# A graph attention layer with an expert FFN: weight splits and value tiles in another order, b2 loaded later, and the router's matmuls by token groups

## The chip, the core and the metric

The kernel runs on one core of a Trainium2 chip. The core has TensorE (matrix products), VectorE, ScalarE, GpSimd and SyncE, each with a program of its own, linked by semaphores only, and DMA queues that move data between HBM and the on-chip memory. The metric is the device time of one launch in microseconds; the median of repeated runs counts.

## What is computed

96 tokens of 1024 values go through an attention layer over a graph and then through a feed-forward layer with 8 experts. The reference, cut to what matters (`ln` is the layer norm without weights; `mask` is built from 1536 edges and their types):

```python
h = ln(x)
q, k, v = h @ wq.T + bq, h @ wk.T + bk, h @ wv.T + bv
q2, k2, v2 = heads(q @ wiq.T + biq), heads(k @ wik.T + bik), heads(v @ wiv.T + biv)   # 16 heads of 64
attn = softmax(q2 @ k2.T / 8 + mask)
x1 = x + join(attn @ v2) @ wo.T + bo
xf = ln(x1)
logits = xf @ Wr + br                                # the router, 8 experts
weights = softmax(where(logits >= second_largest, logits, -inf))
out = x1 + sum_e weights[:, e] * (gelu(xf @ W1[e] + b1[e]) @ W2[e] + b2[e])
```

## The kernel before

**Weights.** All nine matrices are cut into 36 chunks of 1 MB ([128 x 4 x 512] fp32) and stream through `ring`, ten slots in the on-chip memory. SyncE issues them in the order of a table (L317): WQ 0 to 3, then WV, WK, WIQ and WIK mixed (chunks 4 to 19), WIV (20 to 23), WO (24 to 27), W1 (28 to 31), W2 (32 to 35). A slot is filled again when the chunk ten places earlier has been used.

**Two ways to multiply.** Most chunks are the stationary side of fp32 matmuls: `strips` (L772) loads 64 columns at a time, the first strip on columns 0 to 63 of the array and the second on columns 64 to 127, and streams the 96 tokens through. An fp32 matmul is two passes, and the trace counts passes. The chunks of WV, WIV and W2 (4, 8, 12, 16, 20 to 23, 32 to 35) are the moving side instead, and go through faster as fp32r: ScalarE copies a chunk to `w_hi` in that type (`split_hi`, L394), VectorE subtracts that from the chunk to make `w_lo` (`split_lo`, L597), and `split_chunk` (L835 to L837) multiplies hi x hi, hi x lo and lo x hi. Chunks 4 and 8 come early and are split in two halves each (`early_split_hi` L398 and L399, `early_split_lo` L603), with semaphores `early_hi` and `early_lo` for the first half and `hi_done` and `lo_done` for the second; `parts_of` says in which of four places a chunk's halves lie.

**The order.** Nothing schedules this at run time: each engine's program is written out by hand, in a row, and an engine that waits holds back all that stands behind it. The places that the change touches are these:

- ScalarE loads the small table `b2` three times into 24 rows of `b2_all` (L440) ahead of chunk 8's split, and copies it to `b2_stack` (L452); VectorE makes the rows' low parts from it (one subtraction over 24 x 1024). TensorE uses the result only near the end, in the sum of the experts.
- The values `v` come out of chunks 4, 8, 12 and 16 token by token. ScalarE scales each half by the norm's factor into `v2n_all` (`value_rows`, L403), TensorE transposes it (L890), VectorE adds the bias (`value_tiles`), ScalarE and VectorE split it (`value_hi`, and `value_lo` at L613), and chunks 20 to 23 use it. Half 1 needs chunk 16, and stands on ScalarE behind the splits of chunks 20 and 21.
- After chunk 27 VectorE adds x to the attention's result (the residual x1, L681, in four pieces), TensorE takes the mean of x1 (`stat<-q,mean_w`, since `x1` lies in the buffer of `q`), VectorE centres it (L691, into the buffer of `k`), ScalarE squares it (L476), VectorE sums the squares (L694), TensorE sums over the partitions (L1001, `x1_var_done`), and then multiplies the centred tokens by the router `Wr`.
- The router (L1003 to L1005): eight fp32 matmuls, one for each 128 of the 1024 values, with the 96 centred tokens as the stationary side and 8 columns of `wr` (a part of `cols_sb`) as the moving side. Its result goes to VectorE (`logits_done`), which finds the two best experts and makes the gates; W1's chunk 29 follows on TensorE, and the norm's factor is applied later.

Only these lines are needed in their own words:

```python
split_hi(20); split_hi(21); value_rows(1)          # ScalarE, in this order
split_lo(32); split_lo(33)                         # VectorE, ahead of the residual
last = nc.tensor.matmul(aux[0][0:N, 0:EXPERTS], x1c[:, kt], wr[:, kt], ...)   # TensorE, the router
```

Of the kernel before, what the change touches and what calls it, by code (L numbers as in the profile page):

```python
# [5 lines left out]
ALU = mybir.AluOpType  # L6
ACT = mybir.ActivationFunctionType
F32 = mybir.dt.float32
# [6 lines left out]
N = 96  # L15
D = 1024
KT = D // P
# [4 lines left out]
EXPERTS = 8  # L22
# [9 lines left out]
PER = 2  # L32
HALF = D // 2
KG = KT // 2
CPM = 4
CHUNKS = MATS * CPM
STRIP = P // 2
# [11 lines left out]
EARLY = (4, 8)  # L49
# [4 lines left out]
RING = 10  # L54
# [6 lines left out]
def gnn_ffn_kernel(nc, xT, x, weights, cols, edge_cols, edge_rows, type_weights, bo, b1, br, b2, out):  # L61
    ctx = ExitStack()
    with ctx:
# [29 lines left out]
        x1c = k  # L93
# [207 lines left out]
        def parts_of(c):  # L301
            return SPLIT.index(c) % PARTS

        def landed(engine, c):
            engine.wait_ge(w_landed[c % RING], 16 * (c // RING + 1))

# [75 lines left out]
        def _(act):  # L382
# [6 lines left out]
            def split_hi(c):  # L389
                landed(act, c)  # L390
                if SPLIT.index(c) >= PARTS:

                    act.wait_ge(chunk_done, SPLIT[SPLIT.index(c) - PARTS] + 1)
                act.copy(w_hi[:, parts_of(c)], ring[:, c % RING]).then_inc(hi_done, 1)  # L394

            def early_split_hi(c):
                landed(act, c)
                act.copy(w_hi[:, parts_of(c), 0:PER], ring[:, c % RING, 0:PER]).then_inc(early_hi, 1)  # L398
                act.copy(w_hi[:, parts_of(c), PER:], ring[:, c % RING, PER:]).then_inc(hi_done, 1)  # L399

            def value_rows(h):
                act.wait_ge(chunk_done, last_chunk_of(WV, h) + 1)
                act.activation(cut(nat, h), stat[0:N, :], ACT.Copy, scale=rstd_n[:, 0:1]).then_inc(v_nat, 1)  # L403

            def value_hi(i):
                act.wait_ge(v_ready, i + 1)
                act.copy(quad(v_hi, i), quad(v, i)).then_inc(v_hi_done, 1)

            def softmax_exp(g):
                act.wait_ge(prob_ready, g + 1)  # L410
                for i in range(4):
                    last = act.activation(prob[0:N, g, i], prob[0:N, g, i], ACT.Exp, bias=smax[:, g, i:i + 1],  # L412
                                          accum_out=ssum[:, g, i:i + 1])
                last.then_inc(exped, 1)
# [21 lines left out]
            for i in range(3):  # L436
                act.wait_ge(keys_done, i + 1)
                act.copy(keys[:, 512 * i:512 * (i + 1)], aux[i][:, :]).then_inc(keys_out, 1)
            for group in range(3):
                act.dma_start(b2_all[STACK_ROWS.start + EXPERTS * group:STACK_ROWS.start + EXPERTS * (group + 1), :], b2)\  # L440
                    .then_inc(b2_landed, 16)
            early_split_hi(8)
            act.wait_ge(rstd_n_ready, 1)
            value_rows(0)
# [3 lines left out]
            act.activation(tw[:, 2, :], tw[:, 1, :], ACT.Exp, scale=-1.0).then_inc(act_step, 1)  # L448
            act.wait_ge(act_step, 2)
            act.activation(tw[:, 3, :], tw[:, 2, :], ACT.Ln, bias=1.0).then_inc(tw_ready, 1)  # L450
            act.wait_ge(b2_landed, 48)
            act.copy(b2_stack, b2_sb).then_inc(b2_hi, 1)  # L452
            act.dma_start(br_sb[:, :], br.to_broadcast([N, EXPERTS])).then_inc(small_landed, 16)
            value_hi(0)
            split_hi(12)
            split_hi(16)
            split_hi(20)
            split_hi(21)
            value_rows(1)
            softmax_exp(0)  # L460
            softmax_exp(1)
            value_hi(1)
# [5 lines left out]
            v2n_copy(0)  # L468
            softmax_exp(3)
            probT_copy(2)  # L470
            probT_copy(3)
            v2n_copy(1)
            split_hi(32)
            split_hi(33)
            act.wait_ge(x1_centered, 4)
# [14 lines left out]
        def _(dve):  # L490
# [107 lines left out]
                                  ALU.subtract).then_inc(lo_done, 1)  # L598

            def early_split_lo(c):  # L600
                for made, done, part_ in ((early_hi, early_lo, slice(0, PER)), (hi_done, lo_done, slice(PER, KG))):
                    dve.wait_ge(made, (EARLY if made is early_hi else SPLIT).index(c) + 1)
                    dve.tensor_tensor(w_lo[:, parts_of(c), part_], ring[:, c % RING, part_],  # L603
                                      w_hi[:, parts_of(c), part_].bitcast(F32), ALU.subtract).then_inc(done, 1)

            def value_tiles(i):
                dve.wait_ge(vT_done, i + 1)
# [19 lines left out]
            for i in range(2):  # L627
# [16 lines left out]
            dve.wait_ge(low_rows_ready, 1)  # L644
            dve.wait_ge(b2_hi, 1)
            dve.scalar_tensor_tensor(b2_stack, b2_stack.bitcast(F32), low_rows[STACK_ROWS, :], b2_sb,
                                     ALU.mult, ALU.add).then_inc(b2_split, 1)
            evacuate(6)
            value_lo(0)
            split_lo(12)  # L650
# [3 lines left out]
            evacuate(9)  # L654
            split_lo(16)
            evacuate(10)
            split_lo(20)
            scores(0)
            scores(1)
            evacuate(11)  # L660
            split_lo(21)
            normalise(0)
            normalise(1)
            evacuate(12)
            value_tiles(1)
            value_lo(1)
            evacuate(13)
            split_lo(22)
            scores(2)
            scores(3)  # L670
# [2 lines left out]
            normalise(3)  # L673
            attention_sum(0)
            attention_sum(1)
            split_lo(32)
            split_lo(33)

            def residual(done, count, first, end, from_):
                dve.wait_ge(done, count)  # L680
# [9 lines left out]
            for i in range(4):  # L690
                dve.tensor_tensor(pair_of(x1c, i), pair_of(x1, i), of_token(stat[:, 0:N], PER), ALU.subtract)\  # L691
                    .then_inc(x1_centered, 1)
            dve.wait_ge(x1_squared, 1)
            dve.tensor_reduce(part[:, 0], x1_sq[:, :, :].rearrange("p t n -> p n t"), axis=AX_X, op=ALU.add)\  # L694
                .then_inc(x1_sums, 1)
# [72 lines left out]
        def _(pe):  # L768
# [53 lines left out]

            def split_chunk(c, hi, lo, to, first=0, end=HALF):
                m, kg, h = chunk_of(c)
                if c in EARLY:
                    pe.wait_ge(early_lo, EARLY.index(c) + 1)
                else:
                    pe.wait_ge(lo_done, SPLIT.index(c) + 1)
                out_ = to[0:N, first:end]
                for i in range(KG):  # L830
                    kt = KG * kg + i
                    if c in EARLY and i == PER:
                        pe.wait_ge(lo_done, SPLIT.index(c) + 1)
                    w_h, w_l = w_hi[:, parts_of(c), i, first:end], w_lo[:, parts_of(c), i, first:end]
                    nc.tensor.matmul(out_, hi[:, kt], w_h, start=(m != W2 and kt == 0), stop=False)  # L835
                    nc.tensor.matmul(out_, hi[:, kt], w_l, start=False, stop=False)  # L836
                    last = nc.tensor.matmul(out_, lo[:, kt], w_h, start=False, stop=(kt == KT - 1))  # L837
                last.then_inc(chunk_done, 1)
# [162 lines left out]
            nc.tensor.matmul(stat[0:N, 128:129], part[:, 0], mean_w[:, 0:1], start=True, stop=True)\  # L1001
                .then_inc(x1_var_done, 1)
            for kt in range(KT):  # L1003
                last = nc.tensor.matmul(aux[0][0:N, 0:EXPERTS], x1c[:, kt], wr[:, kt], start=(kt == 0), stop=(kt == KT - 1))
            last.then_inc(logits_done, 1)  # L1005
            quad_chunk(29, quad_places(w1_bank[0]), x1c, ready_x1)
            pe.wait_ge(x1_rdiag, 1)
# [76 lines left out]
```

## Time and profile before

| | us |
|---|---|
| median of 3 runs (133.34 to 133.6) | 133.56 |
| the profiled execution, by the same measure | 133.89 |
| its span in the trace | 132.1 |
| TensorE busy with matmuls | 120.9 (92%) |
| VectorE busy | 73.6 (56%) |
| ScalarE busy | 48.2 (36%) |

The span runs from the first instruction to the last event that the profiler saw; the profiled execution's own time holds 1.8 us more around it. The page cuts the span into 40 slices of 3.3 us; a digit is a busy share in tenths. A timeline row reads: start in us, length in us, engine, line, operation, result and inputs by the program's names, shape, count, and in brackets how long the engine had been idle and what ended that. `PEld` is TensorE's loading of stationary data, `ACT` is ScalarE, `DVE` is VectorE, and a `q` behind an engine's name is its queue of DMA issues.

### The profile page before, as it was taken

To read this page: it belongs to the slowest core of one execution; us is meant where nothing else is said; L and a number is where in the kernel's file an instruction comes from. 1 tells how busy PE (TensorE), PEld (TensorE's weight loads), DVE (VectorE), ACT (ScalarE), POOL (GpSimd) and SP (SyncE) were. 2 spreads that over 40 slices of the span, in tenths; PEclk is the share of its full clock that TensorE was granted. 3 is DMA by queue.
4 is the path that set the end of the run, shared out by engine and by line. 5 is a ranking of instruction groups with operands and counts; after the bars stand their busy time and mean duration, and the time that the engine had idled before them with its cause. 6 is when DMAs were issued, how large, how long until landed. Compare 5 with 4: busy or idle time off the path is not lost.

```text
span 132.1 us, 4254 instructions
## 1 busy us (share of the span) xinstructions
PE 120.9 (92%) x1920; PEld 102.9 (78%) x1920; DVE 73.6 (56%) x152; ACT 48.2 (36%) x83; POOL 17.2 (13%) x46
## 2 busy tenths in 40 slices
PE   6899987999999999998495999999959999999992
PEld 2489955898799889867394676799958999868881
DVE  0554939946357941803996797201873639667031
ACT  3040055005385005007985748044600713491000
POOL 7205079960000000000000000000000010000000
PEclk9999999999999999999999999999999999999999
DMA  4999999999999999999999999999930000000012
GB/s 129 401 419 423 414 429 415 274 404 420 412 424 410 422 419 417 424 417 419 419 424 414 419 424 419 419 419 315 350 151 5 5 0 5 0 0 5 0 37 82
DMA packets 6421, 39.00 MB, mean 295 GB/s; under 512 B 1210, under 2 KB 1674, under 8 KB 1796
## 3 DMA queue, kind: packets, MB, share of 16 engines
q1 hardware_dynamic: 6100, 38.49, 72.3%
q8 instruction: 15, 0.25, 0.7%
q10 hardware_dynamic: 304, 0.25, 0.7%
q14 instruction: 2, 0.02, 0.0%
HBM read 38.34 MB, written 0.39 MB: 293 GB/s over the span
## 4 chain that ended last, share of the span: by engine, by line
PE 42%; DMA 34%; DVE 13%; ACT 4%; SPq 3%; issue 2%; DVEq 0%
DMA ring<-weights 34%; PE acc L772 19%; DVE w_lo L597 5%; ACT w_hi L394 3%; PE stat L835 3%; PE aux L835 2%; PE aux L837 2%; PE stat L837 2%; PE aux L836 2%; PE stat L836 2%; DVE smax L585 2%; DVE prob L581 2%; PE stat L772 1%; SPq L317 1%; PE aux L984 1%
## 5 line engine op out<-in xcount | busy, mean ns | idle before, releaser
L772 PE MATMUL acc<-k,ring 128*64 128x96 f32 x704 | 30.8, 247 | 0.0
L772 PEld LDWEIGHTS acc<-k,ring 128*64 128x64 f32 x704 | 29.5, 137 | 1.2 <-issue 0.8
L597 DVE TENSOR_TENSOR w_lo<-ring,w_hi 128x2048 fp32r<-128x2048 f32 x10 | 22.9, 2287 | 9.1 <-ACT w_hi L394 9.1
L394 ACT CAST w_hi<-ring 128x2048 fp32r<-128x2048 f32 x10 | 18.9, 1899 | 20.6 <-DMA ring<-weights 20.6
L772 PE MATMUL acc<-q,ring 128*64 128x96 f32 x512 | 22.6, 247 | 0.0
L772 PEld LDWEIGHTS acc<-q,ring 128*64 128x64 f32 x512 | 21.5, 137 | 1.1 <-issue 0.8
L772 PE MATMUL acc<-xc,ring 128*64 128x96 f32 x256 | 11.4, 247 | 0.7 <-DVE xc L505 0.6
L374 POOL TENSOR_SCALAR hot<-scratch,ecol_f,code 128x96 bf16<-128x96 f32 x12 | 11.4, 967 | 3.7 <-DVE code L541 3.7
L772 PEld LDWEIGHTS acc<-xc,ring 128*64 128x64 f32 x256 | 10.7, 137 | 1.4 <-DMA ring<-weights 1.4
L379 POOL TENSOR_TENSOR rstd_n<-rscr_n,mhalf 96x1 f32<-96x1 f32 x1 | 0.6, 569 | 77.9 <-DVE rscr_n L697 77.9
L398 ACT CAST w_hi<-ring 128x1024 fp32r<-128x1024 f32 x2 | 2.1, 1046 | 17.6 <-DMA ring<-weights 17.6
L533 DVE TENSOR_TENSOR k<-acc,cols_sb 128x192 f32<-128x192 f32 (+1 forms) x6 | 2.5, 422 | 10.0 <-PE acc L772 10.0
L835 PE MATMUL stat<-w_hi,h_hi 128*96 128x512 f32 x16 | 6.6, 412 | 1.4 <-DVE w_lo L603 1.4
L412 ACT ACTIVATE prob<-prob,smax 96x96 f32<-96x96 f32 x16 | 5.8, 365 | 2.3 <-DVE smax L586 2.3
L603 DVE TENSOR_TENSOR w_lo<-ring,w_hi 128x1024 fp32r<-128x1024 f32 x4 | 4.9, 1264 | 3.1 <-ACT w_hi L398 3.1
L837 PE MATMUL stat<-w_hi,h_lo 128*96 128x512 f32 x16 | 6.3, 394 | 0.0
L836 PE MATMUL stat<-w_lo,h_hi 128*96 128x512 f32 x16 | 6.3, 392 | 0.0
L835 PE MATMUL aux<-w_hi,h_hi 128*96 128x512 f32 (+1 forms) x16 | 5.5, 343 | 0.0
L837 PE MATMUL aux<-w_hi,h_lo 128*96 128x512 f32 (+1 forms) x16 | 5.4, 337 | 0.0
L836 PE MATMUL aux<-w_lo,h_hi 128*96 128x512 f32 (+1 forms) x16 | 5.4, 336 | 0.0
L835 PEld LDWEIGHTS stat<-w_hi,h_hi 128*96 128x96 f32 x16 | 2.6, 161 | 3.1 <-issue 1.9
L618 DVE TENSOR_TENSOR k<-aux,cols_sb 128x384 f32<-128x384 f32 x2 | 1.1, 558 | 6.9 <-PE aux L943 6.9
(178 smaller groups left out, 172.2 us busy)
## 6 DMA issues: line engine op xcount, KB each, us to landing
ring<-weights SPq DMA_DIRECT2D x36, 1024.0 KB, 17.4
x_sb<-xT SPq DMA_DIRECT2D x1, 240.0 KB, 3.0
out<-v2n_all SPq DMA_DIRECT2D x1, 192.0 KB, 2.1
out<-v2n_all SPq DMA_DIRECT2D x2, 96.0 KB, 1.7
x_sb<-xT ACTq DMA_DIRECT2D x1, 144.0 KB, 3.2
b_all<-b ACTq DMA_DIRECT2D x3, 32.0 KB
cols_sb<-cols SPq DMA_DIRECT2D x1, 56.0 KB, 7.4
ecol<-edge_cols SPq DMA_DIRECT2D x1, 18.0 KB, 8.5
```

The lines of the kernel that those rows point to most:

```text
L374: last = pool.tensor_scalar(dst_hot[:, c], iota_f[:, :], ecol_f[:, 1, c:c + 1], code[:, c:c + 1], ALU.is_equal, ALU.mult)
L394: act.copy(w_hi[:, parts_of(c)], ring[:, c % RING]).then_inc(hi_done, 1)
L412: last = act.activation(prob[0:N, g, i], prob[0:N, g, i], ACT.Exp, bias=smax[:, g, i:i + 1], accum_out=ssum[:, g, i:i + 1])
L533: dve.tensor_tensor(to, from_, b, ALU.add).then_inc(evac, 1)
L581: dve.scalar_tensor_tensor(s, aux[g][0:N, 0:4 * N].rearrange("p (h n) -> p h n", h=4), SCALE, mask[:, :].unsqueeze(1).to_broadcast([N, 4, ...
L585: then(dve.tensor_reduce(smax[:, g], s, axis=AX_X, op=ALU.max))
L597: dve.tensor_tensor(w_lo[:, parts_of(c)], ring[:, c % RING], w_hi[:, parts_of(c)].bitcast(F32), ALU.subtract).then_inc(lo_done, 1)
L603: dve.tensor_tensor(w_lo[:, parts_of(c), part_], ring[:, c % RING, part_], w_hi[:, parts_of(c), part_].bitcast(F32), ALU.subtract).then_in ...
L772: last = nc.tensor.matmul(to[j:j + STRIP, first:first + N], w[:, j:j + STRIP], rhs, start=start, stop=stop)
L835: nc.tensor.matmul(out_, hi[:, kt], w_h, start=(m != W2 and kt == 0), stop=False)
L836: nc.tensor.matmul(out_, hi[:, kt], w_l, start=False, stop=False)
L837: last = nc.tensor.matmul(out_, lo[:, kt], w_h, start=False, stop=(kt == KT - 1))
```

## The change

Six pieces. Chunks 4 and 8 are split in quarters instead of halves, with three counts of `early_hi` and `early_lo` for each chunk, and TensorE waits before each quarter. The three loads of `b2`, its copy and its subtraction move from the first quarter of the program to a place behind the attention's values. `value_rows(1)` goes ahead of chunk 20's split on ScalarE, and `value_hi(1)` between the first two groups of the softmax. On VectorE the scores, `value_tiles(1)` and `value_lo(1)` go around chunk 20's lower part, and chunk 21's lower part behind `normalise(1)`. Chunk 33's lower part moves from ahead of the residual to behind the centring of x1. And each of the router's matmuls becomes two: tokens 0 to 63, whose result lies on partitions 0 to 63, and tokens 64 to 95, on partitions 64 to 95.

```diff
@@ early_split_hi (ScalarE), and the new early_count
+        def early_count(c, i):
+
+            return (KG - 1) * EARLY.index(c) + i + 1
...
             def early_split_hi(c):
                 landed(act, c)
-                act.copy(w_hi[:, parts_of(c), 0:PER], ring[:, c % RING, 0:PER]).then_inc(early_hi, 1)
-                act.copy(w_hi[:, parts_of(c), PER:], ring[:, c % RING, PER:]).then_inc(hi_done, 1)
+                for i in range(KG):
+                    act.copy(w_hi[:, parts_of(c), i], ring[:, c % RING, i])\
+                        .then_inc(hi_done if i == KG - 1 else early_hi, 1)
@@ ScalarE's program
-            for group in range(3):
-                act.dma_start(b2_all[STACK_ROWS.start + EXPERTS * group:STACK_ROWS.start + EXPERTS * (group + 1), :], b2)\
-                    .then_inc(b2_landed, 16)
...
             split_hi(16)
+            value_rows(1)
             split_hi(20)
...
             v2n_copy(0)
+            for group in range(3):
...
             v2n_copy(1)
+            act.wait_ge(b2_landed, 48)
+            act.copy(b2_stack, b2_sb).then_inc(b2_hi, 1)
             split_hi(32)
@@ early_split_lo and VectorE's program
-                for made, done, part_ in ((early_hi, early_lo, slice(0, PER)), (hi_done, lo_done, slice(PER, KG))):
...
+                for i in range(KG):
+                    last = i == KG - 1
+                    dve.wait_ge(*((hi_done, SPLIT.index(c) + 1) if last else (early_hi, early_count(c, i))))
+                    dve.tensor_tensor(w_lo[:, parts_of(c), i], ring[:, c % RING, i],
+                                      w_hi[:, parts_of(c), i].bitcast(F32), ALU.subtract)\
+                        .then_inc(lo_done if last else early_lo, 1)
...
+            value_tiles(1)
+            split_lo(20)
...
+            dve.scalar_tensor_tensor(b2_stack, b2_stack.bitcast(F32), low_rows[STACK_ROWS, :], b2_sb,
+                                     ALU.mult, ALU.add).then_inc(b2_split, 1)
             split_lo(32)
-            split_lo(33)
...
+            split_lo(33)
             dve.wait_ge(x1_squared, 1)
@@ split_chunk (TensorE)
-                    if c in EARLY and i == PER:
-                        pe.wait_ge(lo_done, SPLIT.index(c) + 1)
+                    if c in EARLY:
+                        pe.wait_ge(*((lo_done, SPLIT.index(c) + 1) if i == KG - 1 else (early_lo, early_count(c, i))))
@@ the router (TensorE)
             for kt in range(KT):
-                last = nc.tensor.matmul(aux[0][0:N, 0:EXPERTS], x1c[:, kt], wr[:, kt], start=(kt == 0), stop=(kt == KT - 1))
+                for rows in (slice(0, STRIP), slice(STRIP, N)):
+                    last = nc.tensor.matmul(aux[0][rows, 0:EXPERTS], x1c[:, kt, rows], wr[:, kt], start=(kt == 0),
+                                            stop=(kt == KT - 1))
             last.then_inc(logits_done, 1)
```

Three places of the engines' rows. First ScalarE at the values' second half: `v2n_all<-stat,rstd_n` is `value_rows(1)`, `v_hi` is `value_hi(1)`, and `w_hi<-ring` are the splits of chunks 12, 16, 20 and 21 in this order. Before:

```order
L407 CAST v_hi<-xc 128x384 [waits v_ready]
L394 CAST w_hi<-ring 128x2048 [waits w_landed2]
L394 CAST w_hi<-ring 128x2048 [waits w_landed6]
L394 CAST w_hi<-ring 128x2048 [waits chunk_done,w_landed0]
L394 CAST w_hi<-ring 128x2048 [waits chunk_done,w_landed1]
L403 ACTIVATE v2n_all<-stat,rstd_n 96x512 [waits chunk_done]
L412 ACT_TABLE_LOAD
L412 ACTIVATE prob,ssum<-prob,smax 96x96 [waits prob_ready]
```

and after:

```order
L412 CAST v_hi<-xc 128x384 [waits v_ready]
L398 CAST w_hi<-ring 128x2048 [waits w_landed2]
L398 CAST w_hi<-ring 128x2048 [waits w_landed6]
L408 ACTIVATE v2n_all<-stat,rstd_n 96x512 [waits chunk_done]
L398 CAST w_hi<-ring 128x2048 [waits chunk_done,w_landed0]
L417 ACT_TABLE_LOAD
L417 ACTIVATE prob,ssum<-prob,smax 96x96 [waits prob_ready]
L417 ACTIVATE prob,ssum<-prob,smax 96x96 x3
L412 CAST v_hi<-xc 128x384 [waits v_ready]
```

The value rows stand two splits earlier, ahead of chunk 20's, and chunk 21's split stands behind the values and the softmax.

Second, VectorE around the residual (`q2<-…,x_sb` is the residual, `k<-q2,stat` the centring, `part<-k2` the sum of squares, `w_lo<-ring` the lower parts of chunks 32 and 33). Before:

```order
L618 TENSOR_TENSOR k<-aux1,cols_sb 128x384 [waits heads_done]
L597 TENSOR_TENSOR w_lo<-ring,w_hi 128x2048 [waits hi_done] x2
L681 TENSOR_TENSOR q2<-acc0,x_sb 128x384 [waits chunk_done,xb_ready]
L681 TENSOR_TENSOR q2<-acc1,x_sb 128x192 [waits tile_done]
L681 TENSOR_TENSOR q2<-aux0,x_sb 128x96 [waits tile_done]
L681 TENSOR_TENSOR q2<-aux2,x_sb 128x96 [waits chunk_done]
L691 TENSOR_TENSOR k<-q2,stat 128x192 [waits x1_mean_done,x1_ready]
L691 TENSOR_TENSOR k<-q2,stat 128x192 x3
L694 TENSOR_REDUCE part<-k2 128x96 [waits x1_squared]
```

and after:

```order
L625 TENSOR_TENSOR k<-aux1,cols_sb 128x384 [waits heads_done]
L681 SCALAR_TENSOR_TENSOR b2_stack_all<-b2_stack_all,low_rows,b2_all 24x1024 [waits b2_hi,low_rows_ready]
L602 TENSOR_TENSOR w_lo<-ring,w_hi 128x2048 [waits hi_done]
L687 TENSOR_TENSOR q2<-acc0,x_sb 128x384 [waits chunk_done,xb_ready]
L687 TENSOR_TENSOR q2<-acc1,x_sb 128x192 [waits tile_done]
L687 TENSOR_TENSOR q2<-aux0,x_sb 128x96 [waits tile_done]
L687 TENSOR_TENSOR q2<-aux2,x_sb 128x96 [waits chunk_done]
L697 TENSOR_TENSOR k<-q2,stat 128x192 [waits x1_mean_done,x1_ready]
L697 TENSOR_TENSOR k<-q2,stat 128x192 x3
L602 TENSOR_TENSOR w_lo<-ring,w_hi 128x2048 [waits hi_done]
L701 TENSOR_REDUCE part<-k2 128x96 [waits x1_squared]
```

One of the two subtractions has moved from ahead of the residual to between the centring and the sum, and b2's sum (24x1024) stands ahead of the other.

Third, TensorE between chunks 28 and 29 (`acc0<-k,ring`): `stat<-mean_w,part` is the sum of the squares over the partitions, `aux0<-cols_sb,k` the router. Before:

```order
L772 MATMUL acc0<-k,ring 64x96 x27
L1001 MATMUL stat<-mean_w,part 96x1 [waits x1_sums]
L1004 MATMUL aux0<-cols_sb,k 96x8 x8
L772 MATMUL acc0<-k,ring 64x96 [waits x1_centered,w_landed9]
```

and after:

```order
L779 MATMUL acc0<-k,ring 64x96 x27
L1006 MATMUL stat<-mean_w,part 96x1 [waits x1_sums]
L1010 MATMUL aux0<-cols_sb,k 64x8
L1010 MATMUL aux0<-cols_sb,k 32x8
L1010 MATMUL aux0<-cols_sb,k 64x8
L1010 MATMUL aux0<-cols_sb,k 32x8
...
L1010 MATMUL aux0<-cols_sb,k 64x8
L1010 MATMUL aux0<-cols_sb,k 32x8
L779 MATMUL acc0<-k,ring 64x96 [waits x1_centered,w_landed9]
```

Eight matmuls on 96 columns have become sixteen that change between 64 and 32.

## Rows read from the trace of the kernel before

**Rows 1.** The page: engines' totals, and TensorE's clock and the bytes by slice.

```profile
PE 120.9 (92%) x1920; PEld 102.9 (78%) x1920; DVE 73.6 (56%) x152; ACT 48.2 (36%) x83; POOL 17.2 (13%) x46
...
PEclk9999999999999999999999999999999999999999
...
GB/s 129 401 419 423 414 429 415 274 404 420 412 424 410 422 419 417 424 417 419 419 424 414 419 424 419 419 419 315 350 151 5 5 0 5 0 0 5 0 37 82
```

**Rows 2.** TensorE's waits: who waits for whom; total us, times, longest us.

```profile
PE aux L890 <- ACT v2n_all L403: 2.4, 1, 2.4
PE stat L835 <- DVE w_lo L603: 1.4, 1, 1.4
PE stat L835 <- DVE v_lo L613: 1.4, 1, 1.4
PE stat L772 <- DVE q L681: 1.4, 1, 1.4
```

**Rows 3.** Timeline from chunk 32's landing to the mean of x1.

```profile
90.90 1.90 ACT L394 CAST w_hi<-ring 128x2048 fp32r<-128x2048 f32 x1 [3.12 <-DMA ring<-weights]
...
92.66 4.13 PE L772 MATMUL acc<-k,ring 128*64 128x96 f32 x96
92.83 2.29 DVE L597 TENSOR_TENSOR w_lo<-ring,w_hi 128x2048 fp32r<-128x2048 f32 x1 [2.04 <-ACT w_hi L394]
...
95.33 2.29 DVE L597 TENSOR_TENSOR w_lo<-ring,w_hi 128x2048 fp32r<-128x2048 f32 x1 [0.20 <-ACT w_hi L394]
97.54 0.82 DVE L681 TENSOR_TENSOR q<-acc,x_sb 128x384 f32<-128x384 f32 x2
...
98.15 0.88 PE L772 MATMUL stat<-q,mean_w 128*64 128x96 f32 x16 [1.36 <-DVE q L681]
```

**Rows 4.** Timeline of ScalarE: b2's loads, and the first copy of attention's values.

```profile
19.27 0.85 ACTq L440 DMA_DIRECT2D b_all<-b  x2
...
79.97 0.60 ACT L422 COPY v2n_all<-stat 96x512 f32<-96x512 f32 x1
```

**Rows 5.** Stretches: length; PE, PEld, DVE, ACT, POOL busy; PEclk, DMA share, GB/s.

```profile
21.00:22.50 1.50, 1.50 (x8) 1.05 (x7) 1.47 (x4) 0.67 (x2) 1.50 (x2) 1.00 1.03 424
22.50:26.50 4.00, 4.00 (x77) 3.45 (x77) 3.93 (x26) 0.00 (x0) 4.00 (x6) 1.00 1.03 301
```

**Rows 6.** Timeline from the centring of x1 to the gates' diagonals.

```profile
101.88 1.15 DVE L691 TENSOR_TENSOR k<-q,stat 128x192 f32<-128x192 f32 x4 [0.90 <-PE stat L772]
...
103.94 1.54 DVE L694 TENSOR_REDUCE part<-k 128x96 f32<-128x768 f32 x1 [0.91 <-ACT k L476]
...
106.13 1.44 PEld L1004 LDWEIGHTS aux<-cols_sb,k 128*96 128x96 f32 x16
...
107.59 2.67 PEld L772 LDWEIGHTS acc<-k,ring 128*64 128x64 f32 x64
...
110.01 1.02 DVE L727 TENSOR_TENSOR prob<-ident,gate 96x384 f32<-96x384 f32 x2
```

**Rows 7.** The chain that ended last, around the router: start, length, what.

```profile
106.04 0.26 PE stat L1001 x2
106.30 1.37 PE aux L1004 x16
107.66 2.79 PE acc L772 x64
...
110.62 2.64 PE acc L772 x64
```

**Rows 8.** Stretches at the program's end, columns as in group 5.

```profile
129.60:131.90 2.30, 0.00 (x0) 0.00 (x0) 0.42 (x1) 0.00 (x0) 0.00 (x0) 1.00 0.28 78
132.00:132.10 0.10, 0.00 (x0) 0.00 (x0) 0.00 (x0) 0.00 (x0) 0.00 (x0) 0.50 0.00 0
```

**Rows 9.** Timeline of TensorE at the program's start.

```profile
1.23 2.74 PE L842 MATMUL acc<-b_all 128*128 128x512 bf16 x6 [1.23 <-DVE b_all L499]
4.11 1.23 PE L772 MATMUL stat<-x_sb,mean_w 128*64 128x96 f32 x12
```

More of the change, by code:

```diff
@@ L450, in _ @@
             act.activation(tw[:, 3, :], tw[:, 2, :], ACT.Ln, bias=1.0).then_inc(tw_ready, 1)
-            act.wait_ge(b2_landed, 48)
-            act.copy(b2_stack, b2_sb).then_inc(b2_hi, 1)
             act.dma_start(br_sb[:, :], br.to_broadcast([N, EXPERTS])).then_inc(small_landed, 16)
@@ L456, in _ @@
             split_hi(16)
+            value_rows(1)
             split_hi(20)
+            softmax_exp(0)
+            value_hi(1)
+            softmax_exp(1)
             split_hi(21)
[L459 to L462, printed above, removed]
             split_hi(22)
@@ L468, in _ @@
             v2n_copy(0)
+            for group in range(3):
+                act.dma_start(b2_all[STACK_ROWS.start + EXPERTS * group:STACK_ROWS.start + EXPERTS * (group + 1), :], b2)\
+                    .then_inc(b2_landed, 16)
             softmax_exp(3)
@@ L600, in early_split_lo @@
             def early_split_lo(c):
-                for made, done, part_ in ((early_hi, early_lo, slice(0, PER)), (hi_done, lo_done, slice(PER, KG))):
-                    dve.wait_ge(made, (EARLY if made is early_hi else SPLIT).index(c) + 1)
-                    dve.tensor_tensor(w_lo[:, parts_of(c), part_], ring[:, c % RING, part_],
-                                      w_hi[:, parts_of(c), part_].bitcast(F32), ALU.subtract).then_inc(done, 1)
+                for i in range(KG):
[4 more added lines that the diff above has]
+                        .then_inc(lo_done if last else early_lo, 1)
             def value_tiles(i):
@@ L643, in _ @@
             value_tiles(0)
[L644 to L647, printed above, removed]
             evacuate(6)
@@ L656, in _ @@
             evacuate(10)
-            split_lo(20)
             scores(0)
@@ L660, in _ @@
             evacuate(11)
-            split_lo(21)
[L662 to L667, printed above, removed]
+            value_tiles(1)
+            split_lo(20)
+            value_lo(1)
+            evacuate(12)
+            normalise(0)
+            evacuate(13)
+            normalise(1)
+            split_lo(21)
             split_lo(22)
@@ L675, in _ @@
             attention_sum(1)
+            dve.wait_ge(low_rows_ready, 1)
+            dve.wait_ge(b2_hi, 1)
+            dve.scalar_tensor_tensor(b2_stack, b2_stack.bitcast(F32), low_rows[STACK_ROWS, :], b2_sb,
+                                     ALU.mult, ALU.add).then_inc(b2_split, 1)
             split_lo(32)
-            split_lo(33)
             def residual(done, count, first, end, from_):
@@ L824, in split_chunk @@
                 m, kg, h = chunk_of(c)
-                if c in EARLY:
-                    pe.wait_ge(early_lo, EARLY.index(c) + 1)
-                else:
+                if c not in EARLY:
                     pe.wait_ge(lo_done, SPLIT.index(c) + 1)
```

## The prediction

> **What bounds the kernel now.** I read the page first: TensorE is busy for almost the whole span at the full granted clock [rows 1], so what matters is where it is *not* busy. The view of TensorE's waits gives that [rows 2]: before the loads of chunk 4's halves (1.4 us), before the second transposes of the values (2.4), before chunk 20 (1.4) and before the mean of x1 (1.4). The rest of that list lies in the first 7 us, and no wait of TensorE stands after the mean of x1, so from 98.15 us to the end the kernel is one unbroken row of matmuls. The second view is the weight stream: between 410 and 430 GB/s in nearly every slice up to chunk 33 [rows 1], so a chunk's landing is set by the bytes ahead of it and not by when it was asked for. Third, the timeline around the last wait [rows 3]: chunk 32 lands and ScalarE starts its upper part at 90.90, VectorE its lower part at 92.83, then the same pair for chunk 33 (its lower part at 95.33), and only behind those two subtractions the residual at 97.54, for which TensorE waits. TensorE had ended chunk 26 and its piece of chunk 27 at 92.66 + 4.13 = 96.79.
>
> **The change part by part.** The edits before 90 us remove three of the four waits. Chunk 4 in quarters: the first piece is half as long on ScalarE and VectorE, so the greater part of the 1.4 us goes; I take 1.0. The value rows before chunk 20's upper part instead of behind those of chunks 20 and 21 [rows 2]: all 2.4 go. The second value tiles before the lower part of chunk 20: all 1.4 go. That is 4.8 us in which TensorE arrives earlier, at 96.8 - 4.8 = 92.0 instead of 96.8. None of it reaches the end by itself, since what TensorE needs there is the residual, and that stands behind chunk 32 on VectorE in the new order too.
>
> So the end of this part is set by the landing of chunk 32. b2's three small loads cost the stream while they ran: 301 GB/s over 4.0 us against 424 shortly before [rows 5], which is (424 - 301) x 4.0 / 424 = 1.2 us of weights. They were issued at 19.27 and now go out behind the copy of the first value half, which stood at 79.97 [rows 4] and comes some 4 us earlier, near 76, when chunks 27 to 30 are on their way. Chunks 7 to 27 land some 1.2 us sooner, which nobody waits for, and chunk 32 has paid the same by the time it lands. I take 90.9 as before (if the loads cost nothing there, 89.7). On ScalarE the wait for b2 now stands ahead of chunk 32's upper part and on VectorE b2's sum ahead of its lower part; the dip in the stream was over 7 us after the issue, so b2 should be there near 83, and the two cost nothing unless it took 12 us.
>
> From there: upper part 1.90, lower part 2.29, and the residual starts where chunk 33's subtraction started before, 95.33 instead of 97.54 less the overlap that two neighbours show: 95.33 - 92.83 = **2.50 us gained** [rows 3].
>
> Chunk 33's lower part does not vanish. It now stands between the centring of x1 and the sum of its squares. Centring ends at 101.88 + 1.15 = 103.03 on the old clock, the subtraction (2.29, overlapping by 0.08) ends at 105.2, the sum (1.54) at 106.7 [rows 6]; before it had ended at 105.48, ahead of TensorE, which finished chunk 28 at 106.04 [rows 7]. TensorE's variance matmul now waits 0.7 us and about 0.1 for the hand-over: **0.8 us lost**. The gate's chain behind it (VectorE is done with the diagonals at 111.03, [rows 6]) is needed only behind chunks 29 and 30, at 110.62 + 2.64 = 113.3 [rows 7], so it follows without a further wait.
>
> **The router.** Now 16 passes (two for each fp32 matmul) with 96 weight columns and 8 moving columns take 1.37 us, 86 ns each, whatever the moving side is: the load decides [rows 7]. New are 32 passes on two parts, 64 and 32 columns wide. If the parts run side by side as the 64-column strips do (2.64 us for 64 passes, 41 ns each, [rows 7]), the bounds are 32 x 41 ns = 1.3 us and, if a pass lasts as its columns do and the narrow one hides behind the wide one, 16 x 86 x 64/96 ns = 0.9 us; with 0.1 us for entering the narrow form after the variance matmul the difference is -0.4 to 0, and I take -0.2.
>
> Against that stands what a change of the array's column width costs. Chunk 29, which follows 96-column matmuls, takes 2.79 us; chunk 30, which follows strips, 2.64: 0.15 for one change [rows 7]. Behind short passes it is less: from the router's first load to chunk 29's first load it is 107.59 - 106.13 = 1.46 us, against 1.37 for the passes, 0.09 [rows 6, 7]. The trace has no change from 64 to 32 columns. If it counts like 64 to 96, the new router makes 16 changes more than the old (one on entry, 15 inside): 16 x 0.10 = 1.6 to 16 x 0.15 = 2.4, plus a little where a narrow part runs alone. I take **1.7 lost**, since the passes are short, and keep -0.4 and 2.6 as ends.
>
> The Trainium skill ("TensorEngine Tiling (Array Packing)", Key Properties) lists 128x64 and 128x32 as two configurations, says that changing the tiling mode, "not just tile", drains the engine, and that tiles of one mode load and multiply in parallel. The trace agrees for 64 against 96 columns (the 0.15 above); that the same holds for 64 against 32 no row shows. By the rule the router loses, by the second sentence alone it would gain.
>
> **The clock.** TensorE would now be ready at 92.0 and get the residual at 95.04 + 98.15 - 97.54 = 95.65 [rows 3]: 3.6 us without a matmul, where the longest gap so far is 2.4. The granted clock stayed at 1.00 over that one [rows 1, 2], but behind the last matmul, at 129.6, it was still 1.00 up to 131.9 and 0.50, the lower of its two levels (1.2 GHz), at 132.0 [rows 8]. So 2.4 us of idling sufficed once and did not another time, and 3.6 is longer than both. If it falls, the passes behind the gap run at half speed for a while. Lower bound 0; upper bound from the start of the program, where TensorE works from 1.23 us on and the mean's passes from 4.11 to 5.34 last 1.23 / 12 = 103 ns [rows 9] against 0.88 / 16 = 55 ns for the same passes at 98.15 [rows 3]: some 4 us at about half speed, 2 lost. I take 1.2.
>
> **The rivals.** The terms add up against the profiled execution's own 133.89 us, which lies 0.33 above the median of 133.56; I take 0.33 off.
>
> 1. Widths drain and the clock falls (forecast): 133.56 - 2.50 + 0.8 + 1.7 + 1.2 = **134.8**, slower; own range 133.8 to 135.8. For it: 0.15 for every change of width that the trace shows; a gap longer than the one after which the clock fell. Against it: the two parts share no column.
> 2. Widths drain, the clock stays: 133.6, the same. For it: the 2.4 us gap did nothing.
> 3. The two parts run side by side, the clock falls: 133.56 - 2.50 + 0.8 - 0.2 + 1.2 = 132.9, faster. It decides on the other side as soon as a change from 64 to 32 columns costs less than about 0.02 us (16 x 0.02 - 0.2 is what the other terms leave below 133.3).
> 4. Side by side and the clock stays: 131.7, faster.
> 5. The stream does not pay for b2 a second time: chunk 32 lands 1.2 us sooner, the gap before the mean shrinks to 2.4 and the clock has less reason to fall: 133.6 - 1.2 = 132.4 even with drains, faster.
>
> That the change does not do what it says is no rival for the order: the engines' rows stand as the diff says. It is one for the router, and that is rival 1 and 2.
>
> **How the numbers follow.** Chances: 0.42, 0.19, 0.22, 0.11, 0.06. A measurement of this kernel tells about 0.2% (0.27 us) from no change. Case 1 is slower in 0.39 and the same in 0.03; case 2 is the same in 0.09, faster in 0.06, slower in 0.04; case 3 faster in 0.17, the same in 0.05; cases 4 and 5 faster in 0.16, the same in 0.01. That makes faster 0.39, the same 0.18, slower 0.43. The cases lie on both sides, so the range is wide: 131.6 to 135.5 leaves out the lower part of case 4 and the upper end of case 1, under 2 in 10 together.
>
> **What would show it.** In the new profile: no TensorE wait before the value transposes and before chunk 20 (the first part); a single TensorE wait of 3 to 4 us before the mean of x1, ended by the residual, which starts right behind chunk 32's lower part near 95 us; 0.7 to 0.9 us before the variance matmul; the router's 32 passes in 2.9 to 4 us (drains) or 0.9 to 1.4 (side by side); a granted clock below 1.00 in the slices behind the gap, or not. The forecast is wrong if the router takes under 1.5 us, if the clock stays at 1.00, or if chunk 32 lands away from 90.9.

## The result, and the profile after

The changed kernel takes **138.09 us** (median of 4, 137.28 to 138.32) against 133.45 (133.24 to 133.60): **1.034 times** the time before, 95% interval 1.029 to 1.039. Slower was forecast, but 134.8 with a range up to 135.5; the kernel is 2.6 us beyond it. Where a kernel's clock falls in some executions and not in others, the lowest and the highest time are given below, and a ratio stands for the executions within 1.5% of the lowest.

The profiled execution took 137.28 us, span 135.5. Its page, for [rows 1]:

```profile
PE 125.2 (92%) x1936; PEld 106.4 (78%) x1936; DVE 73.5 (54%) x156; ACT 48.3 (36%) x87; POOL 17.0 (13%) x46
...
PEclk9999999999999999999999999999559999999999
...
GB/s 152 409 413 420 421 425 413 418 356 413 423 424 413 423 418 426 418 418 416 416 413 425 423 283 389 418 418 416 150 5 0 5 0 5 0 5 0 0 28 88
```

Two slices at a granted clock of 0.5 are new. The deep dip in the stream has moved from the slice at 23 us to the one at 78 us, and a shallow one, 356 GB/s, has come at 27 us. TensorE's waits, for [rows 2]:

```profile
PE stat L779 <- DVE q L687: 4.8, 1, 4.8
...
PE stat L1006 <- DVE part L701: 0.6, 1, 0.6
...
PE stat L840 <- DVE w_lo L602: 0.4, 1, 0.4
PE stat L840 <- DVE w_lo L609: 0.2, 1, 0.2
```

Three waits have nearly gone, as meant; the one before the mean of x1 has grown from 1.4 to 4.8 us, and one of 0.6 before the variance is new. The timeline from there, for [rows 3, 6]:

```profile
87.90 4.13 PE L779 MATMUL acc<-k,ring 128*64 128x96 f32 x96
92.04 1.90 ACT L398 CAST w_hi<-ring 128x2048 fp32r<-128x2048 f32 x1 [7.96 <-DMA ring<-weights]
93.97 2.29 DVE L602 TENSOR_TENSOR w_lo<-ring,w_hi 128x2048 fp32r<-128x2048 f32 x1 [6.63 <-ACT w_hi L398]
...
96.18 0.81 DVE L687 TENSOR_TENSOR q<-acc,x_sb 128x384 f32<-128x384 f32 x2
...
96.79 1.55 PE L779 MATMUL stat<-q,mean_w 128*64 128x96 f32 x16 [4.76 <-DVE q L687]
...
104.07 2.28 DVE L602 TENSOR_TENSOR w_lo<-ring,w_hi 128x2048 fp32r<-128x2048 f32 x1
...
104.30 2.86 PE L779 MATMUL acc<-k,ring 128*64 128x96 f32 x64
...
107.80 0.33 PE L1006 MATMUL stat<-mean_w,part 128*96 128x1 f32 x2 [0.64 <-DVE part L701]
...
108.06 3.03 PE L1010 MATMUL aux<-cols_sb,k 128*64 128x8 f32 x32
...
111.02 2.86 PE L779 MATMUL acc<-k,ring 128*64 128x96 f32 x64
```

TensorE is through at 87.90 + 4.13 = 92.03, chunk 32 lands only then, and two conversions and a residual later, at 96.79, the mean starts. Its 16 passes take 1.55 us instead of 0.88. Stretches of the same execution (length; PE, PEld, DVE, ACT, POOL busy; clock, DMA share, GB/s) say why:

```profile
78.00:82.00 4.00, 4.00 (x32) 2.88 (x30) 1.40 (x4) 0.65 (x3) 0.00 (x0) 1.00 1.03 285
92.10:95.10 3.00, 0.00 (x0) 0.00 (x0) 1.12 (x1) 2.40 (x2) 0.00 (x0) 1.00 0.98 410
95.50:101.50 6.00, 4.71 (x60) 4.71 (x60) 1.75 (x4) 0.94 (x1) 0.00 (x0) 0.50 0.14 59
102.50:104.00 1.50, 1.50 (x16) 1.38 (x16) 0.99 (x4) 0.00 (x0) 0.00 (x0) 1.00 0.00 0
```

The clock falls to its lower level (1.2 GHz) while TensorE waits, and stays there for 5 us of work behind the wait. The sections of the table below run from the start of one row of the timelines to the start of the next; two more rows of the kernel before are needed for it:

```profile
103.18 2.86 PE L772 MATMUL acc<-k,ring 128*64 128x96 f32 x64
...
105.97 0.33 PE L1001 MATMUL stat<-mean_w,part 128*96 128x1 f32 x2
```

| section | before, us | after, us | difference | forecast |
|---|---|---|---|---|
| start of the mean of x1 | 98.15 | 96.79 | -1.36 | -2.50 |
| mean to start of chunk 28 (clock) | 5.03 | 7.51 | +2.48 | +1.2 |
| chunk 28 to the variance | 2.79 | 3.50 | +0.71 | +0.8 |
| variance and router | 1.62 | 3.22 | +1.60 | +1.7 |
| chunk 29 to the end of the execution | 26.30 | 26.26 | -0.04 | 0 |
| sum | | | +3.39 | +1.2 |

The sum is 137.28 - 133.89. It explains this execution, the shortest of four; the median of all is another 0.8 above it, and run 12 below shows one of that length.

### The profile page after: what moved, and what is told of

It is laid out like the page before. It is cut to its first block, busy times and chain, and to the rows that moved or that the text cites. A ratio compares the mean times of both kernels' runs of the same rounds, so it can differ in the third digit from the quotient of the medians.

```text
span 135.5 us, 4294 instructions
## 1 busy us (share of the span) xinstructions
PE 125.2 (92%) x1936; PEld 106.4 (78%) x1936; DVE 73.5 (54%) x156; ACT 48.3 (36%) x87; POOL 17.0 (13%) x46
## 4 chain that ended last, share of the span: by engine, by line
PE 51%; DMA 32%; DVE 10%; ACT 3%; issue 2%; DVEq 0%
DMA ring<-weights 32%; PE acc L779 24%; DVE w_lo L602 7%; PE stat L779 3%; ACT w_hi L398 3%; PE aux L1010 2%; PE aux L840 2%; PE aux L842 2%; PE aux L841 2%; PE acc L847 2%; PE aux L779 2%; PE stat L840 2%; PE stat L842 1%; PE stat L841 1%; PE aux L1024 1%
## 5 line engine op out<-in xcount | busy, mean ns | idle before, releaser
L403 ACT CAST w_hi<-ring 128x512 fp32r<-128x512 f32 x8 | 4.4, 615 | 15.7 <-DMA ring<-weights 15.7
L779 PE MATMUL stat<-q,mean_w 128*64 128x96 f32 x32 | 3.3, 359 | 4.8 <-DVE q L687 4.8
L779 PEld LDWEIGHTS stat<-q,mean_w 128*64 128x64 f32 x32 | 2.6, 215 | 5.1 <-DVE q L687 4.9
L609 DVE TENSOR_TENSOR w_lo<-ring,w_hi 128x512 fp32r<-128x512 f32 x8 | 5.1, 695 | 1.8 <-ACT w_hi L403 1.8
```

The lines of the kernel that those rows point to most:

```text
L403: act.copy(w_hi[:, parts_of(c), i], ring[:, c % RING, i])\
L609: dve.tensor_tensor(w_lo[:, parts_of(c), i], ring[:, c % RING, i], w_hi[:, parts_of(c), i].bitcast(F32), ALU.subtract)\
L779: last = nc.tensor.matmul(to[j:j + STRIP, first:first + N], w[:, j:j + STRIP], rhs, start=start, stop=stop)
```

## The experiments

Ratios are to the kernel before on the same chip. A run is called by its number here.

**1. The changed kernel with the old router.** The edit gives back the line `last = nc.tensor.matmul(aux[0][0:N, 0:EXPERTS], x1c[:, kt], wr[:, kt], ...)`.

> The changed kernel with the router as it was before (8 matmuls on 96 columns): all other edits alone. Theory (every change between 64 and 32 columns stops TensorE for 0.1 us, nothing hides it): the router takes 1.5 us instead of 2.96, all else as in the changed kernel (4.8 us wait before the mean of x1, clock at 0.50 for some 5 us behind it): 1.5 us less, about 136.6. Rival (the router's time was hidden by the gates' chain or the late sum): within 0.4 us of 138.1. Rival (the other edits are harmless and the router is all): 133.5.

134.96 us (133.81 to 135.82), ratio 1.009 (1.006 to 1.012). So the new router costs 3.1 us and not the 1.5 of the theory, and the other edits alone still make the kernel slower, by 0.9%. In the profiled execution (134.20 us) TensorE waits 3.7 us before the mean, and the clock is at 0.50 behind it, so that the mean's passes take 1.55 us instead of 0.88:

```profile
96.44 1.55 PE L779 MATMUL stat<-q,mean_w 128*64 128x96 f32 x16 [3.73 <-DVE q L687]
```

**2. The kernel before with the new router alone.**

```diff
-                last = nc.tensor.matmul(aux[0][0:N, 0:EXPERTS], x1c[:, kt], wr[:, kt], start=(kt == 0), stop=(kt == KT - 1))
+                for rows in (slice(0, STRIP), slice(STRIP, N)):
+                    last = nc.tensor.matmul(aux[0][rows, 0:EXPERTS], x1c[:, kt, rows], wr[:, kt], start=(kt == 0),
+                                            stop=(kt == KT - 1))
```

> The kernel before with the new router alone. Theory: 2.96 us instead of 1.46 on a TensorE that has no idle time behind it, clock at 1.00 throughout: 133.45 + 1.5 = 134.95. Rival (the two parts run side by side and the 2.96 us came from somewhere else in the changed kernel): 133.1 to 133.5.

135.55 to 138.56 in four executions, ratio 1.017 (1.012 to 1.023). The lowest lies 0.6 us above the theory, the others 1.7 to 3.6. The profile is of the longest; its timeline and a stretch:

```profile
106.26 3.36 PE L1005 MATMUL aux<-cols_sb,k 128*64 128x8 f32 x32
109.56 5.39 PE L772 MATMUL acc<-k,ring 128*64 128x96 f32 x64
```

```profile
106.30:108.30 2.00, 2.00 (x23) 1.79 (x22) 0.42 (x2) 0.00 (x0) 0.57 (x1) 1.00 0.00 0
109.00:114.00 5.00, 5.00 (x62) 4.93 (x63) 2.71 (x13) 1.79 (x3) 0.00 (x0) 0.50 0.00 0
```

Chunk 29's 64 passes take 5.39 us instead of 2.86: the clock falls to 0.50 before the router is through, though TensorE never stood still. That had been in neither theory.

**3. b2's loads back at their old place.** Only the three `dma_start` move, ahead of `early_split_hi(8)`; the copy and the sum stay late.

> The changed kernel with b2's three loads issued where they were before (the copy and the sum stay late). Theory (the loads take 1.2 us of the weight stream where they now stand, and chunk 32 is late by that): chunk 32 is there at 90.9 instead of 92.04, the wait before the mean of x1 is 3.6 us instead of 4.8, the clock still falls: 1.1 less, about 137.0; if 3.6 us are short enough for the clock to stay, 134.5. Rival (chunk 32 is late for another reason, the loads are cheap in either place): 92.0, and 138.1.

134.92 to 136.96, ratio 1.014 (1.007 to 1.020). The longer two agree with the theory's 137.0 and have a mean granted clock of 0.975; the shorter two lie some 2 us under it, at 0.987, so the clock fell for less time in them. The timeline of the longest:

```profile
91.02 1.90 ACT L398 CAST w_hi<-ring 128x2048 fp32r<-128x2048 f32 x1 [6.72 <-DMA ring<-weights]
...
95.76 1.55 PE L779 MATMUL stat<-q,mean_w 128*64 128x96 f32 x16 [3.52 <-DVE q L687]
```

Chunk 32 is there at 91.02 instead of 92.04 and the wait is 3.5 us, as the theory says: the late loads delay it by 1.0 us. The other traces bear it out: chunk 32's upper part starts between 91.70 and 93.09 us in all twelve traces with the loads late, and between 90.50 and 91.02 in all five with the loads early (four of them of the kernel before or a variant of it). The loads are 3 x 32 KB, which the stream would move in 96 / 424 = 0.23 us.

**4. The lower parts off the residual's path**, in the changed kernel. On VectorE:

```diff
-            split_lo(32)
...
-            split_lo(33)
             dve.wait_ge(x1_squared, 1)
...
                 .then_inc(x1_sums, 1)
+            split_lo(32)
...
             hidden(0)
-            split_lo(34)
+            split_lo(33)
             weigh(0)
             hidden_lo(0)
             hidden(1)
-            split_lo(35)
+            split_lo(34)
             weigh(1)
             hidden_lo(1)
+            split_lo(35)
```

> The changed kernel with the lower parts of chunks 32 and 33 taken off the residual's path: 32 behind the sum of squares, 33, 34 and 35 each one place later than the change has them. Theory (the wait for chunk 32's lower part is the gap, and the gap is what drops the clock): no wait before the mean of x1 (TensorE there at 92.1 instead of 96.8), clock at 1.00 throughout, the mean's section 5.0 us instead of 7.5, no 0.6 us wait before the variance; router still 3.0: 137.3 - 7.8 = 129.5 to 130.2. Rival (VectorE is late elsewhere instead: the gates, or chunk 33's lower part at W2): 131 to 133. Rival (the clock falls for another reason than the gap): about 132.

129.06 to 132.16; the profiled execution 129.56, as the theory has it, two of the four 1 to 2 us above it. The chain that ended last, and a stretch:

```profile
88.37 3.96 PE acc L779 x96
92.33 0.73 PE stat L779 x15
```

```profile
92.00:97.00 5.00, 5.00 (x87) 4.57 (x84) 1.87 (x7) 3.80 (x2) 0.00 (x0) 1.00 0.80 329
```

The mean follows chunk 27's piece without a gap, at full clock. The 3 us of spread come from the router, as the next runs show.

**5. The same with the old router.**

> The variant with the lower parts of chunks 32 and 33 off the residual's path, with the router as before (8 matmuls on 96 columns). Theory (the alternating router costs 1.5 us by its stops and in some executions lowers the clock behind it, which the variant with the new router showed between 129.1 and 132.2 us): 1.5 us less than its undisturbed executions and no spread: 127.6, all within 0.4 us, clock at 1.00 up to the last matmul. Rival (the spread comes from the variant's order, not from the router): the same spread of 3 us, between 127.6 and 130.7.

127.78 (127.40 to 127.83), ratio 0.954 (0.950 to 0.958). With the new router taken out, the spread is gone.

**6. The same, the router's parts grouped**: the loop over `rows` outside, the loop over `kt` inside.

> The same variant with the router's parts in another order: all eight matmuls on columns 0 to 63, then all eight on columns 64 to 95. Same 32 passes, two changes of width instead of sixteen. Theory (the stop goes with the change of width, 0.1 us each; a pass takes 55 ns on 64 columns and 30 on 32): 16 x 0.055 + 16 x 0.03 + 0.2 = 1.6 us for the router, clock stays: 127.7, no spread. Rival (each of the 32 loads costs its 92 ns, whatever stands beside it): 2.9 us, 129.1 or more.

128.02 (127.87 to 128.79). The chain has the router at

```profile
100.19 1.63 PE aux L1010 x32
```

against, in the changed kernel's chain,

```profile
108.13 2.96 PE aux L1010 x32
```

The same 32 passes, 1.63 us instead of 2.96: 14 changes of width fewer save 1.33, 0.095 us each. The stop goes with the change, as the theory says.

**7. The same, the router on two parts of 64 columns**, alternating. `k` has 32 columns more at its end, set to zero.

```diff
...
             for kt in range(KT):
...
+                for first in (0, STRIP):
+                    last = nc.tensor.matmul(aux[0][first:first + STRIP, 0:EXPERTS],
+                                            k_all[:, N * kt + first:N * kt + first + STRIP], wr[:, kt],
+                                            start=(kt == 0), stop=(kt == KT - 1))
```

> The same variant with the router on two equal parts of 64 columns, alternating: tokens 0 to 63, and tokens 64 to 95 with 32 columns behind them whose results nobody reads. Theory (equal widths do not stop TensorE, and run side by side as the 64-column strips do, 41 ns a pass): 32 x 41 ns = 1.3 us for the router, clock stays: 127.4. Rival (changing between two parts stops it, not changing the width): 2.9 us, 129.1 or more, with spread.

127.45 (127.29 to 127.89); in the chain:

```profile
100.75 1.04 PE aux L1014 x32
```

33 ns a pass, against 1.63 / 32 = 51 where the parts follow each other (run 6): two parts of equal width run side by side, and changing between them stops nothing. Once more, in five executions:

> The fastest version again (lower parts off the residual's path, router on two parts of 64 columns), with more rounds: 127.3 to 127.9 as before, 4.5% under the kernel before.

127.25 (126.89 to 127.74), ratio 0.952 (0.949 to 0.954): the fastest version, 6.4 us under the kernel before, though run 5 is not told from it for certain.

**8. The same as run 5, the old router computed twice**, to have a router as long as the new one without changes of width.

> The same variant with the router as before, computed twice (16 matmuls on 96 columns, 32 passes, no change of width): as long as the new router, about 2.85 us, without its stops. If the stops lower the clock: 127.6 + 1.4 = 129.0, no spread, clock at 1.00. If 3 us of passes with 8 moving columns do it, whatever their width: executions up to 3 us longer, clock at 0.50 behind the router in some.

128.69 to 132.93, ratio 0.969 (0.959 to 0.978). The profile is of the longest:

```profile
100.63 3.40 PE L1010 MATMUL aux<-cols_sb,k 128*96 128x8 f32 x32
103.96 5.39 PE L779 MATMUL acc<-k,ring 128*64 128x96 f32 x64
```

```profile
103.00:109.00 6.00, 6.00 (x71) 5.97 (x72) 2.89 (x14) 1.79 (x3) 0.00 (x0) 0.50 0.00 0
```

The clock falls here too, before the short passes are through, on an engine that never stood still. So the stops between two widths are not needed to lower it.

**9. The wait filled.** Run 1 with 80 passes into `stat`, which nobody reads, ahead of the wait for the residual: `strips(stat, 0, mean_w, ao[:, i % KT], True, True)`, 20 times.

> The changed kernel with the old router, and 20 more pairs of strips (80 passes that nobody reads, about 3.3 us) on TensorE in the wait before the mean of x1: the wait stays as long, but TensorE works through most of it. Theory (the clock falls because TensorE stands still, and that costs 1.3 us and more behind the wait): clock at 1.00 throughout, the mean's section 5.0 us instead of 6.3, about 132.9 and all executions within 0.4 us, against 133.8 to 135.8 without the passes. Rival (the clock has no part in it): the same times as without, about 135.0; or later, if the passes hold up the mean.

134.03 median (133.24 to 136.21), ratio 1.001 (0.998 to 1.004): 0.9 us under run 1, where the theory had 2 and no spread. The profiled execution, 133.37:

```profile
91.77 3.47 PE L779 MATMUL stat<-k,mean_w 128*64 128x96 f32 x80
96.61 0.88 PE L779 MATMUL stat<-q,mean_w 128*64 128x96 f32 x16 [1.38 <-DVE q L687]
```

The mean starts no sooner than in run 1 (96.61 against 96.44), but its 16 passes take 0.88 us instead of 1.55. So it is TensorE's idling, and not the late residual itself, that lowers the clock behind the wait. Three of the ten executions took 135.3 to 136.2, with a mean granted clock of 0.987 instead of 1.00; of these there is no trace, and where it fell stays open.

**10. The new router in two halves**, in the kernel of run 4: `kt` 0 to 3 behind the first quarter of chunk 28, the rest where it was.

> The variant with the lower parts of chunks 32 and 33 off the residual's path and the new, alternating router, cut in two: the first four tiles of the values after the first quarter of chunk 28, the other four where they were. Same matmuls, same 16 changes of width, but 1.5 us at a time. Theory (a long run of short passes lowers the clock, not the changes of width): 129.1 to 129.6, no spread, clock at 1.00. Rival (every stop counts, wherever it stands): executions up to 132, as with the uncut router.

129.36 (129.10 to 129.57), ratio 0.967 (0.965 to 0.969), no spread:

```profile
98.00 1.50 PE L1007 MATMUL aux<-cols_sb,k 128*64 128x8 f32 x16
99.43 2.20 PE L779 MATMUL acc<-k,ring 128*64 128x96 f32 x48
...
101.82 1.55 PE L1007 MATMUL aux<-cols_sb,k 128*64 128x8 f32 x16
```

```profile
97.00:105.00 8.00, 8.00 (x143) 7.39 (x143) 5.34 (x11) 3.57 (x4) 0.57 (x1) 1.00 0.04 16
```

Every matmul and every change of width is still there. Cut in two by 2.2 us of full passes, the short ones leave the clock at 1.00. The same cut in the kernel before, and in the changed one:

> The kernel before with the new, alternating router in two halves, the first behind the first quarter of chunk 28. Theory (16 changes of width cost 1.5 us, and the clock falls only where 3 us of short passes follow each other): 133.6 + 1.5 = 135.1, no execution over 135.6, against 135.6 to 138.6 with the router in one piece. Rival (the changes of width lower the clock wherever they stand): up to 138 again.

> The changed kernel with the new router in two halves. Theory: the wait before the mean and the fall of the clock behind it stay as they are, the second fall goes, and the first half covers the 0.6 us wait before the variance: the old router's 135.0 + 1.5 - 0.6 = 135.9. Rival: 138, as with the router in one piece.

135.07 (134.95 to 135.41) where the router in one piece gave 135.55 to 138.56, and 136.52 (135.84 to 137.05) where it gave 137.28 to 138.32. The first is the theory to 0.03 us. The second is 0.6 above it; in its profile, of the longest execution, the wait was 4.2 us and the clock stayed low up to 102 us, where in run 1 it was back at 1.00 by 100.

**11. The kernel before with the lower parts off the residual's path** and nothing else.

> The kernel before with one edit: the lower parts of chunks 32 and 33 off the residual's path, as in the fast variants. Theory (the residual waits for chunk 32's landing in either order; freed from it, TensorE starts the mean when it is through with chunk 27): the wait of 1.4 us goes, 133.5 - 1.4 = 132.1; the edits ahead of it are worth the rest, 132.1 - 127.8 = 4.3, only together with it. Rival (the edits ahead bring nothing and this one brings it all): 128 to 129.

132.42 (132.10 to 133.82), ratio 0.992 (0.989 to 0.995): 1.3 us faster. All edits of the change but the router, without this one (run 1), make the kernel 1.3 us slower; with it (run 5) 5.8 us faster.

**12. The changed kernel once more**, for the trace of another execution.

> The changed kernel as it is, once more. Its four executions lay between 137.3 and 138.3, the profiled one at the lower end, with the clock at 0.50 behind the wait alone (95.2 to 102.1). Theory (the alternating router lowers the clock a second time in the longer executions): an execution near 138 shows the clock at 0.50 behind the wait and again behind the router at 108 to 112. Rival (the longer executions only start later or wait longer for chunk 32): one stretch at 0.50, and chunk 32 later than 92.0.

138.11 and 137.88. The trace of the first:

```profile
97.14 1.55 PE L779 MATMUL stat<-q,mean_w 128*64 128x96 f32 x16 [4.70 <-DVE q L687]
...
103.50 2.86 PE L779 MATMUL acc<-k,ring 128*64 128x96 f32 x64
107.00 0.33 PE L1006 MATMUL stat<-mean_w,part 128*96 128x1 f32 x2 [0.64 <-DVE part L701]
107.26 3.03 PE L1010 MATMUL aux<-cols_sb,k 128*64 128x8 f32 x32
110.22 4.47 PE L779 MATMUL acc<-k,ring 128*64 128x96 f32 x64
```

```profile
96.60:99.80 3.20, 2.66 (x34) 2.67 (x36) 0.75 (x3) 0.18 (x1) 0.00 (x0) 0.50 0.14 54
100.00:105.00 5.00, 5.00 (x84) 4.47 (x82) 3.31 (x7) 1.61 (x2) 0.00 (x0) 1.00 0.00 0
107.50:110.10 2.60, 2.60 (x30) 2.31 (x30) 0.29 (x2) 0.00 (x0) 0.57 (x1) 1.00 0.00 0
110.30:113.50 3.20, 3.20 (x42) 3.20 (x44) 2.56 (x13) 1.79 (x3) 0.00 (x0) 0.50 0.00 0
```

The clock falls twice: behind the wait, and again behind the router, where chunk 29 takes 4.47 us instead of 2.86. By the sections of the table this execution has -1.01, +1.33, +0.71, +1.60 and, from chunk 29 on, +1.59: together 138.11 - 133.89 = 4.22. It is as long as the median of the changed kernel, 138.09. Whether the four executions without a trace had the second fall too is not shown, as the mean granted clock is 0.975 in all six, with one long fall or with two shorter ones.

## Why the prediction was wrong

**What held.** The case that was forecast, widths that drain and a clock that falls, is the one that came; its sum was too small. Three waits went and TensorE was ready at 92.03 (forecast 92.0); the residual stood behind chunk 32's lower part; the late sum cost 0.71 us (0.8). The router lost 1.60 in the profile (1.7), and by the mechanism named: run 6 gives 0.095 us for a change between 64 and 32 columns, where the prediction had taken 0.10 to 0.15 from 64 against 96. The Trainium skill's rule ("TensorEngine Tiling (Array Packing)", Key Properties), that a change of mode drains the engine while tiles of one mode work in parallel, is borne out in both halves by runs 6 and 7. Of the rivals, the router side by side is what run 7 has and this change has not.

**"Chunk 32 has paid the same by the time it lands. I take 90.9 as before"** failed: it landed at 92.04, so 1.36 us were gained and not 2.50, and 1.01 in run 12. (One sentence of the prediction puts the residual at 95.33 and a later one at 95.04; the 2.50 belongs to 95.04.) The loads cost their 1.0 us in the late place (run 3). What failed is the other half, that without the early loads the stream would stay 1.2 us ahead. ScalarE starts a chunk's upper part as the chunk lands; for chunks 8 and 12, before and after:

```profile
29.66 1.04 ACT L398 CAST w_hi<-ring 128x1024 fp32r<-128x1024 f32 x1 [7.99 <-DMA ring<-weights]
39.66 1.90 ACT L394 CAST w_hi<-ring 128x2048 fp32r<-128x2048 f32 x1 [0.21 <-DMA ring<-weights]
...
27.92 2.18 ACT L403 CAST w_hi<-ring 128x512 fp32r<-128x512 f32 x4 [6.14 <-DMA ring<-weights]
39.39 1.90 ACT L398 CAST w_hi<-ring 128x2048 fp32r<-128x2048 f32 x1 [1.24 <-DMA ring<-weights]
```

Chunk 8 is 1.74 us ahead, chunk 12 only 0.27: the stream gave the rest back between the two, partly in the dip at 27 us. What took it was not tried and stays open.

**"The clock ... I take 1.2"**, with 2 as the upper end, failed in size in the profiled execution: the clock stayed at half for 5 us of work and cost 2.48. In the other traced one (run 12) the section took 103.50 - 97.14 = 6.36 us, and the clock cost 1.33, close to the forecast. The price changes from execution to execution, and one of the two lies outside the bounds. Run 9 shows that it is the clock: with the wait filled, the same passes run at full speed.

**What was missing altogether** is that the clock can fall a second time, behind the router: the sum has nothing from chunk 29 on, and run 12 has 1.59 us there. The prediction looked for a fall only behind a gap, since the view it had read it from, the end of the program, shows only idling. Of the 3.1 us that the router costs (run 1), 1.6 are its own section, nearly all of it stops, and chunk 29 at half speed accounts for the rest in run 12 (4.47 against 2.86 us). So the shortest execution is long by the landing and the first fall, and run 12 by the landing and the second. The rival that the clock would stay was wrong on both counts.

One ground of that rival was weak: that the clock stayed at 1.00 over the kernel's gap of 2.4 us is what one execution shows. In the trace of the kernel before with the router in halves (run 10) the gap at the same place is 2.8 us, and behind it the clock is at 0.50 from 66 to 68 us. There it need not show in the time, for the weight stream ran on at 438 GB/s: of the 21 executions of the kernel before that were taken beside run 11, 13 have a mean granted clock of 0.985 to 0.987 and 8 of 0.998 to 1.00, and the median of both is 133.69.

## What to carry to other kernels

An edit that lets the main engine arrive earlier is worth nothing, or less, while the work that it then meets waits for something else: here the edits ahead lost 1.3 us without, and gained 4.5 with, the step that moved subtractions that nobody needed yet off the path of the residual (runs 1, 5 and 11). Read the program, in its order, of the engine that releases the next step, and ask of each row ahead whether it must stand there. Splitting a small matmul into parts of unequal width pays for each change between them; parts of equal width, padded if need be, run side by side.

## What the runs showed of the hardware

- The clock can fall without any idling: it went to 0.50 during or right behind 32 fp32 passes with 8 moving columns, with changes of width (runs 2 and 12) and without (run 8). Other executions kept it: in the trace of run 4 the same 32 passes, 2.96 us long, left it at 1.00. With the same matmuls in two halves and 2.2 us of full passes between them it stayed at 1.00 there (run 10). The Trainium skill ("TensorE: Matmul & The Clock Gate", Part 1) says that the clock follows how busy the engine has been. The trace agrees behind the wait, where TensorE had stood still for 4.8 us; at the router the fall came while the profile had TensorE busy for 100% of the time.
- With 8 moving columns in fp32, a change between 64 and 32 columns costs 0.095 us (runs 4 and 6); two parts of 64 columns in turn take 33 ns a pass (run 7) where 96 columns take 86.
- 96 KB in 24 rows on ScalarE's queue cost the weight stream 1.0 us (run 3), over four times what their bytes would take.
